# Where two moving operands lie in SBUF: three small row buffers moved between hT and oT

**Trace summary.** The page is one execution under the profiler, slowest core; times in us unless marked ns, Lnnn a source line. Parts: engine busy times, 40 slices in busy tenths (PEclk is TensorE's granted clock), DMA queues, the critical chain, the costliest instruction groups (busy, mean ns, idle before and its releaser), DMA issues.

```text
span 297.3 us, 6359 instructions
## 1 busy us (share of the span) xinstructions
PE 286.7 (96%) x2266; PEld 270.1 (91%) x2266; DVE 203.8 (69%) x489; ACT 132.8 (45%) x289; POOL 185.2 (62%) x176
## 2 busy tenths in 40 slices
PE   5999799999999999999999999999999999999995
PEld 4489699888998999999999999999999998998994
DVE  1289787856785669675867488667957585748554
ACT  1388263755283246433562437333643465234221
POOL 4068679957695838674894569484867388475010
PEclk9999889999999999999999999999999999999999
DMA  7970442033202150123202230215012200203011
GB/s 220 386 271 1 161 116 51 1 64 94 62 2 33 40 154 30 26 47 109 76 20 53 93 91 2 33 40 177 9 26 47 73 36 21 53 2 106 35 37 71
DMA packets 34433, 22.06 MB, mean 74 GB/s; under 512 B 21602, under 2 KB 28386, under 8 KB 34274
## 3 DMA queue, kind: packets, MB, share of 16 engines
q1 hardware_dynamic: 32146, 17.68, 21.0%
q10 hardware_dynamic: 2128, 3.96, 4.0%
q0 software_dynamic: 128, 0.02, 0.0%
HBM read 16.40 MB, written 5.24 MB: 73 GB/s over the span
## 4 chain that ended last, share of the span: by engine, by line
PE 76%; POOL 10%; DVE 7%; ACT 2%; issue 2%; DMA 2%; DVEq 0%; SPq 0%; POOLq 0%
PE b_qkv L1069 29%; PE b_out L1069 17%; PE b_s L1069 9%; PE b_po L1179 4%; PE b_mix L1082 4%; POOL q_sum L344 3%; POOL QT_lo L323 3%; PE b_s L1164 2%; PE b_po L1164 2%; PE b_out L1245 2%; PE b_out L1253 2%; POOL wqkv_raw L328 2%; POOL Kbd_lo L363 2%; DMA cw<-cs_dram 2%; PE b_out L1243 1%
## 5 line engine op out<-in xcount | busy, mean ns | idle before, releaser
L328 POOL TENSOR_TENSOR wqkv_raw<-wqkv_raw,rowmax 128x512 f32<-128x512 f32 x32 | 33.6, 1051 | 62.7 <-DVE rowmax L760 62.7
L1069 PE MATMUL b_qkv<-hT_hi,wqkv_hi 128*128 128x256 f32 x192 | 53.9, 281 | 0.0
L1069 PE MATMUL b_qkv<-hT_lo,wqkv_hi 128*128 128x256 f32 x192 | 53.6, 279 | 0.0
L1069 PE MATMUL b_qkv<-hT_hi,wqkv_lo 128*128 128x256 f32 x192 | 53.6, 279 | 0.0
L546 ACT ACTIVATE wqkv_raw<-wqkv_raw 128x512 f32<-128x512 f32 x32 | 20.2, 630 | 58.6 <-POOL wqkv_raw L328 58.6
L333 POOL TENSOR_TENSOR wqkv_raw<-wqkv_raw,rowinv 128x512 f32<-128x512 f32 x32 | 34.1, 1068 | 5.2 <-DVE rowinv L768 5.1
L1069 PEld LDWEIGHTS b_qkv<-hT_hi,wqkv_hi 128*128 128x128 f32 x192 | 36.1, 188 | 0.6 <-DVE hT_lo L713 0.5
L1069 PEld LDWEIGHTS b_qkv<-hT_hi,wqkv_lo 128*128 128x128 f32 x192 | 36.6, 190 | 0.0
L1069 PEld LDWEIGHTS b_qkv<-hT_lo,wqkv_hi 128*128 128x128 f32 x192 | 36.1, 188 | 0.0
L363 POOL TENSOR_TENSOR Kbd_lo<-kT_lo,const 128x512 fp32r<-128x512 f32 x32 | 33.6, 1059 | 0.6
L754 DVE TENSOR_TENSOR wqkv_raw<-b_s,const 128x512 f32<-128x512 f32 x32 | 22.1, 692 | 16.0 <-PE b_s L1069 15.6
(11 more groups left out here) (195 smaller groups left out, 782.3 us busy)
## 6 DMA issues: line engine op xcount, KB each, us to landing
xt<-x_dram SPq DMA_DIRECT2D x16, 256.0 KB, 3.7
wfull<-xT_dram SPq DMA_DIRECT2D x8, 512.0 KB, 3.5
out_dram<-afbf_sb SPq DMA_DIRECT2D x16, 256.0 KB, 2.1
wqkv_raw<-wqkv_dram ACTq DMA_DIRECT2D x3, 512.0 KB, 6.2
w2b_raw<-w2b_dram SPq DMA_DIRECT2D x2, 640.0 KB, 7.1
afbf_sb<-afbf_dram ACTq DMA_DIRECT2D x2, 512.0 KB, 5.1
wfull<-wf_dram SPq DMA_DIRECT2D x1, 1024.0 KB, 5.4
w2b_raw<-wo_dram ACTq DMA_DIRECT2D x1, 1024.0 KB, 5.8
```

The source lines that it names most:

```text
L328: nc.gpsimd.tensor_tensor(att[:, u % 2], att[:, u % 2], m, ALU.subtract).then_inc(sm["shifted"], 1)
L1069: last = nc.tensor.matmul(dst, a, b, start=(first and c == 0 and n == 0), stop=(final and c == len(chunks) - 1 and n == 2))
```

**Starting point.**

| what | value |
|---|---|
| time, median of 3 runs | 295.87 us (295.69 to 299.23) |
| profiled execution: its own time, its span | 299.32 us, 297.3 us |
| TensorE products, weight loads: busy | 286.7 us (96%), 270.1 us (91%) |
| VectorE, GpSimd, ScalarE busy | 203.8, 185.2, 132.8 us |
| products on hT: 3 groups of 192 | 53.9, 53.6, 53.6 us busy, 281, 279, 279 ns each |
| products on oT into b_qkv: 3 groups of 112 | 31.3 us busy each, 280, 279, 279 ns each |

**Computes.**

```python
def reference(x, ...):
    x = x + attn(cond(x, itok_B_0_15, cond_weights), Wq, Wk, Wv, Wo)
    x = x + ffn(cond2(x, itok_B_0_7, W, Wr, A, B), ffn_W, ffn_bias, ffn_A, ffn_Bf, coeffs, scales)
    return x
# cond:  einsum('bct,bcd->bdt', x, weights[condition])
# attn:  q, k, v = h @ Wq.T, h @ Wk.T, h @ Wv.T; rotary; causal softmax(q k / 4) v; @ Wo.T
# cond2: x @ W.T + 2 * sum over top-2 experts of gate * (x A_e) B_e
# ffn:   x @ W.T + bias + sum_e coeffs_e scales_e (x A_e) Bf_e
```

**Modification.** Declarations are reordered. hT now comes directly behind ghT; one of the row buffers (rowmax) stands between hT and oT; rowsum, rowinv and ids come behind oT, ahead of Kbd. In bytes of a partition, modulo 256 and counted from wqkv and wo (which have equal offsets): before, hT and oT are both at 192; after, hT is at 0 and oT at 128. The tiles from fw on, as well as Kbd, keep their offset modulo 256. Nothing else differs.

```diff
         ghT_hi, ghT_lo = pair_of("ghT", [P, P])
+        hT_hi, hT_lo = pair_of("hT", [P, C, 2, P])
         rowmax = sb("rowmax", [P, 2, 2 * HKV])
+        oT_hi, oT_lo = pair_of("oT", [P, REP, 2, SEQ_PER_TILE, S])
         rowsum = sb("rowsum", [P, 2, 2 * HKV])
         rowinv = sb("rowinv", [P, 2, 2 * HKV])
         ids = sb("ids", [P, TILES], I32)
-
-        hT_hi, hT_lo = pair_of("hT", [P, C, 2, P])
         Kbd_hi, Kbd_lo = pair_of("Kbd", [P, 2, HKV, P])
-        oT_hi, oT_lo = pair_of("oT", [P, REP, 2, SEQ_PER_TILE, S])
         fw_hi, fw_lo = pair_of("fw", [P, C, FW_ROW])
         bc_hi, bc_lo = pair_of("bc", [P, D])
```

**Predicted.** TensorE was taken to bound the kernel. At 4.4 ns a product, 1.7 us on hT and 1.1 us on oT gave at most 2.8 us; somewhat under half was expected, so 294.6 us, range 292.4 to 297.3.

**Effect.** The edit cost 1.2% of the run time.

The changed kernel took 300.7 us (median of 4 runs, 299.3 to 301.71) beside 296.44 us before: ratio 1.0122, 95% interval 1.0075 to 1.0169. It is slower, by less than 2%. The ratios are estimated from all runs and are not the quotients of the medians, which lie 4.26 us apart here and 0.35 us in the second timing; so the times alone give the size of the loss only roughly, and the traces have to show it.

What follows compares the result with a forecast made beforehand.

Steps and rivals of the forecast that it cites:

- TensorE bounds the kernel here: Where the change acts, the chain that ended last was read as 76% TensorE; nearly all saved TensorE time would count.
- the offset alone doesn't set the level: Products of 256 columns at one offset: 23 steps of 113.5 ns (keys, values), 47 of 117.9 ns (queries).
- the phase of load and stream settles at the low level more often for equal offsets: Products on hT and oT: reason for expecting somewhat under half of the most possible gain, 2.8 us.
- The fused products: Operands already at equal offsets: ten steps of 230 ns, then ten of 227 ns, 0.443 ns a column, taken as a floor.
- The worst case: New offsets put every product on the slow level: 192 + 128 products at 4.4 ns, 1.4 us, so 297.3 us.
- The counts of products in the sum: Of 576 on hT, 384 could gain 1.7 us; of 384 on oT, 256 (assumed two thirds) could gain 1.1 us.

Runs made afterwards that it cites:

- the second timing: The changed kernel, unaltered, timed with more runs beside the kernel before: 299.18 us (10 runs) against 298.83 us (19 runs), ratio 1.0053 (1.0005 to 1.0101).

**Why the prediction was wrong.**

The prediction was 294.6 us, 1.3 us faster than before, from more products at the lower of the two spacings that the trace before shows (113.5 and 117.9 ns). 300.7 us was measured. The main cause of what came instead: the change made the kernel slower by about 2 us (2.0 and 2.3 us in two pairs of traces, 0.7 to 0.8%; measured 1.2%, interval 0.75 to 1.7%, and timed again 0.5%, interval 0.05 to 1.0%), because products of 256 columns follow each other more slowly at the new offsets between moving operand and weight: from 116.75 to 120.03 ns on hT, which went from 192 to 0 bytes beyond its weight modulo 256, and from 116.3 to 119.25 ns on oT, which went from 192 to 128. Nothing else of the change was seen to count: with the new order but the old offsets, restored by padding, the spacings were 116.2 and 116.75 ns, a pair of tiles took 32.0 us, and the time was 297.43 us beside 297.48; with the old order and the weights moved so that the new differences arise, they were 120.05 and 119.3 ns and a pair took 32.35 us. The spacing accounts for 2.0 to 2.3 of the 4.3 us between the first two medians; the rest is within the 4 us by which single executions of one kernel differ, and no run gives it to the change.

Point by point:

- That TensorE bounds the kernel here and that the change can act only through the spacing of its products was right. In four successive pairs of tiles TensorE is busy all the time, at the upper clock, before and after, and a pair grew from 32.0 to 32.4 us. No other engine's busy time behind the first product on hT grew by more than 0.53 us.
- That the offset alone doesn't set the level, since at one offset the trace shows both 113.5 and 117.9 ns, was true of that offset and carried too far. The two levels belong to offset 192. At 64 only the upper one was seen (117.8 ns on all long groups of hT behind the start), at 0 a third, 120 ns. One offset says nothing of what the others can do.
- The step that failed is "the phase of load and stream settles at the low level more often for equal offsets". Products of 256 columns at equal offsets, hT after the change, take 120 ns, 0.469 ns a column, and not one of their groups went to the low level. No row of 256 columns stood behind the step: the only row of products at equal offsets was that of the fused ones. Those have 512 columns a weight load, and settle at 0.443 ns a column; why they do and products of 256 columns don't, no run shows. For oT the step did not even apply, as it came to lie at 128 and not at 0.
- The fused products were also read as having two levels. The ten steps of 230 ns are single ones of 224 to 236 ns, from the uneven start of that group ahead of a steady 226 to 227; after the change the uneven start of the same group was two steps long. It is no second level.
- The worst case was put at 1.4 us, on the belief that 117.9 ns is the slowest that a product can have. The slow end was 120 ns on hT and about 119 on oT, so the loss could reach past the 297.3 us given for that case. The levels of one trace were taken for the bounds of the mechanism.
- The counts of products in the sum (576 on hT, 384 on oT) were sound. Added over all recorded distances in groups, hT grew from 65.26 to 67.10 us and oT (into b_qkv) from 36.87 to 37.80 us, 2.77 us together. Of that, 2.27 us came through to the end. Some 0.3 us of the rest went into the one stretch of some 29 us, between the first two output projections, in which TensorE also waits: it kept its length (28.85 and 28.86 us), while TensorE's idle time in it fell from 0.65 to 0.34 us.
- The two parts add up in time, in part by luck. hT moved alone cost 1.07 us from its first product to the end, oT alone 0.87 us, both (by moved weights) 2.00 us, all against the new order with old offsets, in executions without the stretch of lower clock. But moving oT alone also left two of six groups of keys and values on hT at 113.5 ns, where there had been five, though their own offset stayed. Added over the distances on hT and oT, the growth is 2.04, 1.60 and 2.94 us, and there the parts do not add up.

What stays open: the reads of the two operands getting into each other's way would fit, as it is their difference that counts, but no run shows where in the memory that would be. Nor do the runs show why a group at offset 192 takes 113.5 or 117.8 ns; in the kernel before, the groups of hT kept their level in successive pairs from the second output projection on, and with oT alone moved those of keys and values changed theirs between pairs. Only differences of 0, 64, 128 and 192 bytes were tried, on these two products, hT never at 128 and oT never at 64. So 256 bytes as the period is not established: 0 and 128 came out alike on oT, and 64 shares the 117.8 ns of 192.

**What to carry to other kernels.**

Where TensorE is busy all the time and each product loads a new weight, read the distance between the starts of products, not their duration on record, and compare it between groups of equal shape: some 3 ns on each of 960 products were worth about 2 us of 297 here. The order of declarations then counts, because a small buffer put in between shifts the difference of two operands' addresses; 192 bytes modulo 256 was the best on both operands; on hT 0 was the worst of the three differences tried (192, 64, 0), on oT 128 and 0 were not told apart. Equal offsets went with 0.443 ns a column on products of 512 columns and with 0.469 on products of 256: take the evidence from products with the same number of columns, and move one operand alone by padding to see what the offset does.

**What the runs showed of the hardware.**

The spacing of fp32r products of 256 columns, each with its own 128-column weight load, depended on the difference of the operands' addresses modulo 256: 113.5 or 117.8 ns at 192 (some groups of 12 in between), 117.8 at 64, 118 to 121 at 128, and at 0 between 119.3 and 119.7 in the long groups of hT and 118.5 to 120.5 in those of oT, where the most frequent single distance is 120 ns. Weight loads follow each other at the same pace as the products and overlap them: at 120 ns a load starts every 0.12 us and is on record for 0.19 us. This is the timeline of PEld in the kernel after.

```profile
144.50 0.19 PEld L1068 LDWEIGHTS b_qkv<-hT_lo,wqkv_hi 128*128 128x128 f32 x1
144.62 0.19 PEld L1068 LDWEIGHTS b_qkv<-hT_hi,wqkv_lo 128*128 128x128 f32 x1
144.74 0.19 PEld L1068 LDWEIGHTS b_qkv<-hT_hi,wqkv_hi 128*128 128x128 f32 x1
```

The Trainium skill, page "TensorE: Matmul & The Clock Gate", section "Step-by-step: what each phase is for", says that TensorE reads SBUF through two independent ports, one for the moving operand and one for the weight. Taken alone, that would make the address difference of no account; the runs here differ, with 116.75 ns and 120.05 ns for hT when padding moved only the weights. The same page of the Trainium skill, section "Back-to-back issue gap", gives N / 2.4 + 2.5 ns as the isolated gap between products, with nothing in it for weight loads, which for 256 columns is an estimate of 109.2 ns; the shortest steady distance here, with a weight load for each, was 113.5 ns.
